# Graph layer on one core: second convolution with the next tile's mixing inside a tile, last tile of both convolutions with y as weights

## The edit

- The last destination tile of both convolutions is summed with y as weights (`[128 x 128]` pieces) and the 38 columns of counts as moving operand: 236 matmuls of 38 columns and two of zeros, into bank 6. ScalarE copies the 128 x 152 result, and TensorE turns it back into the usual bank with four transposes. In the first convolution six sources of the next convolution's tile 0 stand between the sums and the turning.
- In the second convolution VectorE's mixing of tile t + 1 stands between the two halves of tile t; ScalarE issues the loads of x and mix for tile t + 2 once the new x of tile t is there; GpSimd's addition of x moves with the mixing.
- Some semaphores are shared.

```diff
+        def aggregate_last(pe, y, b, flag, low_loaded):
+            bank = ps[:, LAST_BANK, 0:K * LAST].rearrange("p (k n) -> p k n", k=K)
+            whole = ps[:, LAST_BANK, 0:K * LAST]
+            pe.wait_ge(ffn_ones, 1)
+            pe.matmul(whole, zero_row[0:1, 0:P], zero_row[0:1], start=True, stop=False)
+            for i in range(T - 1):
+                for h in range(2):
+                    for k in range(K):
+                        pe.matmul(bank[:, k], y[:, i, h, k * P:(k + 1) * P], cbuf[:, b, i, 0:LAST], start=False, stop=False)
...
+            for k in range(K):
+                pe.matmul(bank[:, k], y[0:UP + LAST, T - 1, 0, k * P:(k + 1) * P],
+                          cbuf[0:UP + LAST, b, T - 1, 0:LAST], start=False, stop=False)
+            return pe.matmul(whole, zero_row[0:1, 0:P], zero_row[0:1], start=False, stop=True)
+
+        def turn_last(pe, b):
+            for k in range(K):
+                ins = pe.transpose(ps[0:LAST, b, k * P:(k + 1) * P], turned_last[:, k * LAST:(k + 1) * LAST], ident[:])
+            return ins
+
+        def copy_last(act, n):
+            act.wait_ge(last_agg, n)
+            act.copy(turned_last, ps[:, LAST_BANK, 0:K * LAST]).then_inc(last_out, 1)
...
@@ TensorE, first convolution
-                with pe.Fori(0, LOOPS) as i:
+                with pe.Fori(0, LOOPS - 1) as i:
...
+                turn(T - 4, 0)
+                agg(T - 2, 0, LOOPS)
+                multiply(T - 4, 0)
+                turn(T - 3, 1)
+                pe.wait_ge(conv1_c[1], LOOPS * 16 + 16)
+                aggregate_last(pe, y1, 1, flag, conv1_low).then_inc(last_agg, 1)
+                multiply(T - 3, 1)
...
-                add_sources(pe, y2, 0, range(T - 3))
+                add_sources(pe, y2, 0, range(FILL))
+                pe.wait_ge(last_out, 1)
+                pe.wait_ge(conv1_z, T)
+                turn_last(pe, 1).then_inc(conv1_agg, 1)
+                add_sources(pe, y2, 0, range(FILL, T - 3))
@@ TensorE, second convolution
+                aggregate(pe, y2, T - 2, 0, flag, conv2_low).then_inc(conv2_agg, 1)
+                pe.wait_ge(conv2_c[1], LOOPS * 16 + 16)
+                aggregate_last(pe, y2, 1, flag, conv2_low).then_inc(last_agg, 1)
+                pe.wait_ge(last_out, 2)
+                pe.wait_ge(conv2_z, T)
+                turn_last(pe, 1).then_inc(conv2_agg, 1)
@@ ScalarE, second convolution
-                        act.wait_ge(conv2_new, t + 1)
-                        act.dma_start(xbuf[:, b], ...)
-                        act.dma_start(mixbuf[:, b], ...)
-                        act.wait_ge(conv2_pre, t + 1)
-                        act.activation(zbuf[:, b], zbuf[:, b], ACT.Gelu).then_inc(conv2_gelu, 1)
+                for b in range(2):
+                    x_and_mix(b, b)
+                with act.Fori(0, LOOPS) as i:
+                    for b in range(2):
+                        t = i * 2 + b
+                        gelu2(t, b)
+                        act.wait_ge(conv2_new, t + 3)
+                        x_and_mix(t + 2, b)
+                gelu2(T - 2, 0)
+                copy_last(act, 2)
+                gelu2(T - 1, 1)
@@ VectorE, second convolution
-                with dve.Fori(0, T // 2) as i:
-                    for b in range(2):
-                        first_half(i * 2 + b, b, i)
-                        second_half(i * 2 + b, b)
+                mix(0, 0, 0)
+                with dve.Fori(0, LOOPS) as i:
+                    for b in range(2):
+                        first_half(i * 2 + b, b)
+                        mix(i * 2 + (b + 1), 1 - b, i + b)
+                        second_half(i * 2 + b, b)
+                first_half(T - 2, 0)
+                mix(T - 1, 1, LOOPS)
+                second_half(T - 2, 0)
+                first_half(T - 1, 1)
+                second_half(T - 1, 1)
```

More of the change, by code:

```diff
@@ L254, in gps_layer_kernel @@
         wsem = [sem(f"weight_loaded{i}") for i in range(7)]
-        rows_loaded = sem("rows_loaded")
-        mixrows_loaded = sem("mix_rows_loaded")
-        cols_loaded = sem("bias_columns_loaded")
+        rows_loaded = sem("rows_and_then_bias_of_mix_loaded")
+        mixrows_loaded = sem("mix_rows_and_then_last_weight_loaded")
+        cols_loaded = sem("bias_columns_and_then_w2_loaded")
         last_loaded = sem("last_destinations_loaded")
@@ L840, in gps_layer_kernel @@
         Y1_RING = 4
+        ffn_ones = sem("row_of_zeros_and_then_block_of_ones_ready")
         Y1_BEHIND = 5
@@ L909, in add_last_source @@
             return pe.matmul(ps[:, b, :], cbuf[0:UP + LAST, b, T - 1, :], y[0:UP + LAST, T - 1, 0, :], start=False, stop=True)
+        LAST_BANK = 6
+        turned_last = z32(11800, K * LAST)
+        zero_row = z32(11952, K * LAST // 2).bitcast(F16)
+        last_agg = sem("last_destinations_aggregated_by_columns")
+        last_out = sem("last_destinations_copied")
+        def aggregate_last(pe, y, b, flag, low_loaded):
[7 more added lines that the diff above has]
+                        pe.matmul(bank[:, k], y[:, i, h, k * P:(k + 1) * P], cbuf[:, b, i, 0:LAST], start=False, stop=False)
+            with pe.If(flag > 0):
+                pe.wait_ge(low_loaded, 16 * T)
+                for i in range(T - 1):
+                    for h in range(2):
+                        for k in range(K):
+                            pe.matmul(bank[:, k], y[:, i, h, k * P:(k + 1) * P], clow[:, i, 0:LAST], start=False, stop=False)
+                for k in range(K):
+                    pe.matmul(bank[:, k], y[0:UP + LAST, T - 1, 0, k * P:(k + 1) * P], clow[0:UP + LAST, T - 1, 0:LAST],
+                              start=False, stop=False)
+            for k in range(K):
+                pe.matmul(bank[:, k], y[0:UP + LAST, T - 1, 0, k * P:(k + 1) * P],
+                          cbuf[0:UP + LAST, b, T - 1, 0:LAST], start=False, stop=False)
+            return pe.matmul(whole, zero_row[0:1, 0:P], zero_row[0:1], start=False, stop=True)
+        def turn_last(pe, b):
+            for k in range(K):
+                ins = pe.transpose(ps[0:LAST, b, k * P:(k + 1) * P], turned_last[:, k * LAST:(k + 1) * LAST], ident[:])
[3 more added lines that the diff above has]
+            act.copy(turned_last, ps[:, LAST_BANK, 0:K * LAST]).then_inc(last_out, 1)
         def aggregate(pe, y, t, b, flag, low_loaded):
@@ L922, in gps_layer_kernel @@
         w2raw, wfraw, wtmp, wpow = (late_weight(i) for i in range(4))
-        w2_loaded = sem("w2_loaded")
-        wf_loaded = sem("last_weight_loaded")
         hbuf = pair_of(4864)
@@ L950, in gps_layer_kernel @@
         bvoall = z32(11264, D)
-        conv2_bv = sem("conv2_bias_of_mix_loaded")
-        ffn_ones = sem("ffn_block_of_ones_ready")
         conv2_xu = [sem(f"conv2_x_and_mix_loaded{b}") for b in range(2)]
@@ L1150, in _ @@
                         aggregate(pe, y2, i * 2 + (b + 2), b, flag, conv2_low).then_inc(conv2_agg, 1)
+                pe.wait_ge(conv2_c[0], LOOPS * 16 + 16)
+                pe.wait_ge(conv2_z, T - 1)
+                aggregate(pe, y2, T - 2, 0, flag, conv2_low).then_inc(conv2_agg, 1)
[4 more added lines that the diff above has]
+                turn_last(pe, 1).then_inc(conv2_agg, 1)
             @block.scalar
@@ L1272, in _ @@
                 y2_high(0, 0)
-                with act.Fori(0, LOOPS) as i:
+                with act.Fori(0, LOOPS - 1) as i:
                     for b in (1, 0):
@@ L1278, in _ @@
                         y2_high(t, b)
+                h_high(T - 3, 1)
+                gelu(T - 2, 0)
+                y2_high(T - 3, 1)
+                copy_last(act, 1)
+                h_high(T - 2, 0)
+                gelu(T - 1, 1)
+                y2_high(T - 2, 0)
                 h_high(T - 1, 1)
@@ L1283, in _, with x_and_mix, gelu2 @@
                 act.sem_inc(conv2_new, 2)
-                with act.Fori(0, T // 2) as i:
+                def x_and_mix(t, b):
+                    one = bass.ds(t, 1)
+                    act.dma_start(xbuf[:, b], x_t[one].rearrange("t p n -> (t p) n")).then_inc(conv2_xu[b], 16)
+                    act.dma_start(mixbuf[:, b], mix_dram[one].rearrange("t p n -> (t p) n")).then_inc(conv2_xu[b], 16)
+                def gelu2(t, b):
+                    act.wait_ge(conv2_pre, t + 1)
+                    act.activation(zbuf[:, b], zbuf[:, b], ACT.Gelu).then_inc(conv2_gelu, 1)
+                for b in range(2):
+                    x_and_mix(b, b)
+                with act.Fori(0, LOOPS) as i:
                     for b in range(2):
                         t = i * 2 + b
-                        one = bass.ds(t, 1)
-                        act.wait_ge(conv2_new, t + 1)
-                        act.dma_start(xbuf[:, b], x_t[one].rearrange("t p n -> (t p) n")).then_inc(conv2_xu[b], 16)
-                        act.dma_start(mixbuf[:, b], mix_dram[one].rearrange("t p n -> (t p) n")).then_inc(conv2_xu[b], 16)
-                        act.wait_ge(conv2_pre, t + 1)
```

(44 more changed lines are left out.)

## What the kernel has to compute

```python
def gcn_conv(x, W, b):                       # A: edge counts, dinv = deg ** -0.5
    y = x @ W
    return dinv[:, None] * (A @ (dinv[:, None] * y)) + b

xn = layernorm(x)
h  = gelu(layer_norm(gcn_conv(xn, W1, b1), g1, be1))
h  = layer_norm(gcn_conv(h, W2, b2), g2, be2)
gnn = gelu(h + xn)
# mix: v is scaled by the column sums of a softmax over all nodes
mix = relu(batchnorm((v * colsum[:, None]) @ Wo + bo)) + xn
x  = x + gnn + mix
x  = x + fp8_matmul(layernorm(x), Wf)
```

## Where the time went without the edit

| | before |
|---|---|
| time, median of 3 runs | 1942.41 us |
| profiled execution, its own time | 1938.74 us |
| its span | 1936.9 us |
| PE busy | 1843.8 us (95%) |
| DVE busy | 1329.8 us (69%) |
| ACT busy | 811.1 us (42%) |
| POOL busy | 572.3 us (30%) |
| HBM read, written | 97.04 MB, 53.10 MB |

### Its profile

One profiled execution on the slowest core, in us unless ns is written; L12 is line 12 of the kernel. 1 busy time (PEld: TensorE's weight loads), 2 busy tenths in 40 slices (PEclk: granted clock), 3 DMA queues, 4 the chain that ended last, 5 costly groups with the idle time before them and its releaser, 6 DMA issues. The chain is left out here.

```text
span 1936.9 us, 34280 instructions
## 1 busy us (share of the span) xinstructions
PE 1843.8 (95%) x11569; PEld 949.1 (49%) x11569; DVE 1329.8 (69%) x3613; ACT 811.1 (42%) x2133; POOL 572.3 (30%) x715
## 2 busy tenths in 40 slices
PE   7698999999999999999999999999999999999935
PEld 4355555555555555554544444444444444444412
DVE  5896899999999999995253333333324777777787
ACT  2334788888888888883211111111100000000047
POOL 4022555555555555650000000000001222222223
PEclk9699999999999999999899999999999999999979
DMA  7152111111111111112021111111112333333459
GB/s 250 55 174 98 43 43 42 43 42 42 42 43 43 42 43 42 42 42 83 1 85 61 61 61 63 69 70 62 61 66 84 106 123 125 125 113 107 175 142 121
DMA packets 57299, 151.81 MB, mean 78 GB/s; under 512 B 15841, under 2 KB 16097, under 8 KB 57170
## 3 DMA queue, kind: packets, MB, share of 16 engines
q1 hardware_dynamic: 39714, 117.75, 16.9%
q10 hardware_dynamic: 12384, 22.55, 3.5%
q0 software_dynamic: 5072, 9.87, 3.3%
HBM read 97.04 MB, written 53.10 MB: 78 GB/s over the span
## 5 line engine op out<-in xcount | busy, mean ns | idle before, releaser
L999 PE MATMUL ps<-regionA,regionZ 128*128 128x512 f16 (+1 forms) x2880 | 607.9, 361 | 2.4 <-DVE regionZ L1452 1.8
L1306 POOL TENSOR_SCALAR regionB<-col,regionB 128x128 f16<-128x128 f16 x469 | 349.7, 756 | 273.9 <-PE ps L1009 259.2
L895 PE MATMUL ps<-regionA,regionZ 128*128 128x512 f16 x1740 | 382.8, 380 | 3.0 <-DVE regionZ L1674 3.0
L999 PEld LDWEIGHTS ps<-regionA,regionZ 128*128 128x128 f16 x2880 | 257.8, 98 | 252.4 <-issue 1.5
L895 PE MATMUL ps<-regionB,regionZ 128*128 128x512 f16 x1740 | 380.4, 379 | 0.0
L895 PEld LDWEIGHTS ps<-regionA,regionZ 128*128 128x128 f16 x1740 | 170.4, 98 | 209.7 <-DVE regionZ L1674 3.5
L895 PEld LDWEIGHTS ps<-regionB,regionZ 128*128 128x128 f16 x1740 | 170.2, 98 | 199.0
L1431 DVE TENSOR_SCALAR regionB<-col,regionB 128x128 f16<-128x128 f16 x938 | 219.1, 273 | 0.0
L1601 DVE SCALAR_TENSOR_TENSOR regionZ<-ps,f_z,rows 128x512 f32<-128x512 f32 x30 | 22.5, 750 | 274.0 <-PE ps L909 273.9
L1197 ACT CAST regionB<-ps 128x240 f16<-128x240 f32 x469 | 166.6, 356 | 101.2 <-PE ps L1009 99.6
L1428 DVE TENSOR_TENSOR regionB<-col,regionB 128x240 f16<-128x240 f16 x469 | 196.0, 418 | 0.3 <-issue 0.3
(11 more groups left out here) (245 smaller groups left out, 1993.4 us busy)
## 6 DMA issues: line engine op xcount, KB each, us to landing
regionZ<-counts_dram SPq DMA_DIRECT2D x59, 960.0 KB, 4.7
counts_dram<-regionB SPq DMA_DIRECT2D x30, 928.0 KB, 3.7
regionZ<-in_x ACTq DMA_DIRECT2D x56, 256.0 KB, 3.7
mix_dram<-regionZ SPq DMA_DIRECT2D x30, 256.0 KB, 2.6
regionZ<-mix_dram ACTq DMA_DIRECT2D x30, 256.0 KB, 4.5
out<-regionB SPq DMA_DIRECT2D x30, 256.0 KB, 3.6
out<-regionZ POOLq DMA_DIRECT2D x30, 256.0 KB, 4.6
regionA<-in_W SPq DMA_DIRECT2D x3, 1024.0 KB, 14.2
```

The costliest lines, as they stand in the source:

```text
L895: ins = pe.matmul(ps[:, b, :], cbuf[:, b, i, :], y[:, i, h, :], start=(i == 0 and h == 0), stop=False)
L999: ins = pe.matmul(ps[:, 2 + g % SB, 0:n], gparts[:, b, l, k, :], xparts[:, r, k, a:a + n], start=(k == 0 and l == 0 and r == 0), stop=(k = ...
L1306: ins = pool.tensor_scalar(lowhot[:, u % RING, q], col16[:, 0:P], column(low, t, u, q), None, ALU.is_equal)
```

## Timing with the edit

Change in run time: -0.45%.

| | before | after |
|---|---|---|
| time, median of 5 runs each | 1941.72 us | 1932.37 us |
| ratio of after to before, 95% interval | | 0.9955, 0.9941 to 0.997 |
| profiled execution, its own time; its span | 1938.74; 1936.9 us | 1935.58; 1933.8 us |
| PE, DVE busy | 1843.8, 1329.8 us | 1836.9, 1357.5 us |

The change saves 9.4 us by the medians and 0.45% by the ratio (its interval: 0.30% to 0.59%). Less than that can be seen in the two profiled executions: that of before is faster than all its timed runs, that of after is the slowest of its five, and by the time both reach the same multiplication by W2 near the end of the first convolution the one of after is already 2.0 us late (1397.89 against 1399.91).

A forecast was written before the change was run, and what follows sets the result against it. It took TensorE to run without pause through both convolutions, with VectorE late behind it at the end of the second. From 1942.4 us, less 11.8 (mixing and loads) and 4.0 (shorter sums), it forecast 1926.6 us, range 1919 to 1934.

The forecast's parts named there:

- mixing and loads: Second convolution: with loads two tiles ahead and mixing in Gelu's gap, VectorE catches up with TensorE and ends 11.8 us earlier.
- the shorter sums in the first: Last tile of the first convolution: y as weights moves everything after it earlier by 12.7 - 8.1 - 0.6 = 4.0 us.
- The mixing in Gelu's gap: VectorE, second convolution: mixing during the 0.8 us wait for Gelu makes a tile 7.4 + 3.3 = 10.7 us, under TensorE's 12.7.
- A + 10.8: Second convolution: when VectorE comes free for the last tile, 10.8 us after TensorE ends the last tile but one.
- 8.1 us instead of 12.7: Last tile's sums on TensorE: 236 pairs of a load and 38 columns, plus two of zeros, at 34 ns each.
- ready by about A + 10: Second convolution: last tile's sums ready about 10 us after TensorE ends the tile before, before VectorE is free, costing nothing.
- A + 19.0: Second convolution: VectorE's end, 19.0 us after TensorE ends the last tile but one, instead of 30.8; 11.8 us less.
- only starting earlier: Final stage: claimed only to start earlier, with no gain or loss of its own in the sum.
- The strongest way to a slower kernel: Last tile: weight loads end to end at 98 ns each make it 23.3 us, the kernel 1956 us; chance of slower 0.04.

## Looking back

### Why the prediction was right in direction and range, and too high in its gain

It forecast 1926.6 us, 15.1 us below the 1941.7 of the same session, as 11.8 us from mixing and loads in the second convolution and 4.0 us from the shorter sums in the first, counted from the 1942.4 us of the first three runs of before. Measured were 1932.4 us, 9.4 us less and inside the stated range of 1919 to 1934.

**Main cause of the gain: the loads.** The step was that VectorE lagged because x and mix of a tile arrived late, and that loads two tiles ahead let it keep up with TensorE. That held. The loads used to go out only behind the previous tile's Gelu, so VectorE's tile was a chain through a DMA, about as long as TensorE's 12.7 us, and it never made up a delay: at the end it was 10 us behind. The loads issued two tiles ahead, with everything else as before, brought 1929.5 us against 1940.1, at least the whole gain.

What made them late is more than the order of the instructions. In the kernel before, each load of x and mix went out behind a 960 KB load of counts (0.2 us behind in the third tile, at 1497.53, and 1.0 to 1.8 us behind in those after it) and landed 4.1 and 4.5 us after its issue. In the one traced execution of the kernel with only the last tile changed and the old order kept, the first such loads went out 1.0 us ahead of the counts instead, they landed after 2.7 and 2.9 us, and VectorE kept up at 11.4 us per tile until it waited for TensorE. So with the old order VectorE can keep up or fall behind, and in these two traces it goes with the place of its loads against those of the counts. That the counts are what slows the loads is argued from this; no run moved the counts alone.

**The mixing in Gelu's gap was counted as part of that and was worth nothing.** With the mixing moved as well the kernel took 1929.5 us too. The prediction had 10.7 us for a tile of VectorE with the mixing in the gap; measured in the tiles without a wait for TensorE or a load, it is 11.5 in the gap and 11.4 at the head of the tile, both less than 12.7. The gap is taken away again: the addition that makes the new x (L1784) takes 1.75 us after, 0.69 before, because GpSimd adds x to the next mix at the same time (1.64 us from 1812.73, the addition of VectorE from 1813.18):

```profile
1812.73 1.64 POOL L1423 TENSOR_TENSOR regionZ<-regionZ 128x512 f32<-128x512 f32 x1 [3.65 <-DVE regionZ L1756]
1813.18 1.75 DVE L1784 TENSOR_TENSOR regionB<-regionZ 128x512 f32 x1
```

Over 29 tiles that covers DVE's rise from 1329.8 to 1357.5 us busy. VectorE had the slack, except behind the last tile but one, where it came free at A + 11.5 (A is the end of that tile's sums on TensorE) and not at A + 10.8.

**The step that failed: "8.1 us instead of 12.7" for the last tile, and its sums "ready by about A + 10".** The pace of the pairs was even better than the 34 ns taken: 232 in about 5.8 us, 25 ns each. But the tile has a branch around 236 further matmuls, never run with these data, which the prediction didn't count. At the jump over it TensorE was idle for 4.4 us in the first convolution and 4.2 in the second. In the first the granted clock fell to 0.50 meanwhile, so the next 12 matmuls took 5.1 us instead of 2.6 up to the start of what follows. From the start of the last tile to the first source of the second convolution it was 15.3 us before (1432.44 to 1447.77) and 16.3 after, plus 0.4 for turning: a loss of 1.4 where 4.0 of gain stood. In the second convolution the sums came at A + 15.6 instead of A + 10, and VectorE idled 4.2 us for them: A + 23.5 instead of A + 19.0. There the jump was not all: TensorE paused 2.1 us more between the second and third of the four transposes (1844.2 to 1846.3), and half of VectorE's 4.2 us is that. The kernel with the last tile's new form alone has this second pause too (3.0 us). Without the branch, with its body cut to four matmuls or with the branch ahead of the pairs it is absent (the four take 0.6 to 0.8 us together); what makes it stays open.

Without the branch the same stretch of the first convolution took 8.9 us plus the 0.4 for turning, which gains 6.0 and not 4.0, VectorE ended at A + 19.3, and the kernel took 1924.4 us. That its ratio, 0.9918, is the one forecast (0.992) is partly luck: the quicker pairs gave 2.0 us more than the sum had, and 1.4 us were lost again at the entry of the last stage, which the sum had only starting earlier. With the branch's body cut to four matmuls it was 1925.5 us, with the whole branch ahead of the short pairs 1924.5 us. So the pause comes with the long jump behind short matmuls, and it is what held the gain down.

Why the old form, with the same kind of branch in each tile, never paused, has two answers that no run separates: its branch is jumped while TensorE has 512-column matmuls of 215 ns each to work on, and it goes around 59 matmuls and not 236. That the queue of work ahead hides the jump, with the branch moved too, is argued; no run varied that queue by itself, and where the ends of the jump fall in the code moved with it.

The Trainium skill says in "Runtime: NRT & Kernel Launch", section "Instruction fetch mechanics", that instructions are fetched in blocks of 16 KiB (256 instructions), and that a taken branch whose target is outside the current window of two blocks waits for a DMA to bring it. A matmul here is a load and a multiplication, so as an estimate from that page the long jump crosses 472 instructions, nearly two blocks, and the short one 8. The same section gives TensorE's store 2048 instructions, which the long jump would not leave, and by that figure no pause was due. The traces agree in kind with the window of two blocks: the long jump pauses, the short doesn't, and the instruction queue brings more in the same stretch (1428 to 1450 us; packets, MB, share), first the full change, then the kernel with the branch's body cut short.

```profile
q8 instruction: 5, 0.08, 1.9%
```

```profile
q8 instruction: 3, 0.05, 0.8%
```

With the whole branch ahead of the pairs it brings 5 packets as well and the pauses are 1.1 us: what is fetched goes with the length of the code, and how much of it shows goes with its place.

The same section puts the crossing of a block without a jump at mostly hidden. Here there are small pauses between the short pairs as well, 0.9 us after 220 of them in the second convolution and 0.9 after 200 with the branch left out; that they are such crossings isn't shown.

**What the sizes leave open.** The last tile's new form, with the old mixing and loads, measured 1940.5 us against 1940.1. As VectorE kept up in its traced execution, which it didn't before, the difference isn't the price of the new form by itself; single traces have that at a loss of 1.4 us (full change) and 0.5 us (this kernel, with a pause of 3.7 us) in the first convolution. The full change by its traces loses 1.4 us in the first convolution and saves 7.3 in the second, 5.9 in sum, and by its medians 9.4, with an interval of 5.8 to 11.5. Its difference from the mixing and loads alone (2.9 us by medians) is inside both intervals; its difference from the kernel without the branch isn't.

The strongest way to a slower kernel, weight loads standing end to end at 98 ns, didn't come: 232 loads took 6 us.

### What to carry to other kernels

Ask of a consumer that lags what its chain per tile is, loads included: here a load issued late and behind a larger one, not the work itself, set it, and issuing it two tiles ahead took the wait out. Where a form with many short matmuls replaces few long ones, look at what else stands in that stretch of the program: skipped code is not free there. In this kernel a rarely taken block cost least when it was small or stood ahead of the short work. A saving in a stage that turns the work around (PE to ACT to PE) should be checked for pauses, since one of 4 us also costs clock behind it.

### What the runs showed of the hardware

- 128 x 128 weights in f16 with 38 moving columns run at 25 ns per pair (232 in 5.8 us), about a ninth of the 215 ns with 512 columns.
- A jump over 236 matmuls behind short pairs cost TensorE 3.7 to 4.5 us (four jumps in two traces), with the DMA engines nearly idle (first convolution, share 0.00 to 0.15; 4.4 and 3.7 us) and with them at 0.7 to 1.0 (second convolution; 4.2 and 4.5 us). Ahead of the pairs the same jump cost 0.4 and 0.9 us.
- In the pause of 1440.9 to 1445.3 us the granted clock read 1.00 up to 1444, 0.73 from 1444 to 1445 and 0.50 behind it. It read 0.86 from 1451 to 1452, with TensorE busy since the pause, and 1.00 after that.
- A `tensor_tensor` of VectorE on two f32 inputs of 512 took 1.75 us instead of 0.69 beside a `tensor_tensor` of GpSimd. A `tensor_tensor` that VectorE had begun 0.16 us ahead of GpSimd's kept its 0.68 us (L1758 at 1825.29, GpSimd's at 1825.45). The Trainium skill, in "GPSIMD Engine Reference", section "Specifications", has GpSimd's SBUF interfaces shared with VectorE, with contention for instructions with two SBUF inputs; the trace agrees for the one that began second.
- Loads of 256 KB landed 4.1 and 4.5 us after their issue where they went out up to 1.8 us behind one of 960 KB, and after 2.7 and 2.9 us where they went out ahead of it or some 4.2 us behind (medians between 1500 and 1830 us in two traces).
